# Rank sums, dense weights and softmax passes moved from VectorE to TensorE and ScalarE in a fused embedding kernel

## The edit

Sums over ranks (`found`, `flat`, the dense counts) become bf16 matmuls that accumulate in PSUM, with `ident_bf`, `times_nk` and `times_rank` as one operand. The dense weight is formed as one exponential of a sum of two scores, split into three bf16 parts, instead of a product of two exponentials. The causal mask is added by a matmul; the softmax's subtraction, its scaling and the spreading of weights over heads are done by ScalarE. `DENSE` is 1, so heads, gathers and tiles are the same in number. The three lists of steps are different ones. Cut to its core:

```diff
-TURN_V = """D T M D H L H A D D T M D M L D L T D D D M T D H D M T A T M L D T H M A M M
-            T M A M L L T M L M T L M K K K L K K L M T L K K T K T K K T K T K L T K K T K"""
-TURN_A = """K T H T D T D H D M H D M M A K M H T M T K A L T D D M M T D K M T M A K M M
-            L T M L M T L L K K K K D A T T M T K K M T L T T K D D L K D K T D L K L L L L"""
-TURN_P = """K H D H T K D D D M T D M D K M D T D D H D H D T K M K A M T A D T M M T M A
-            M M T A M T K M M M K T L T L T L K T M T K K L T L L L L K K L K T K T L K L L"""
+TURN_V = """L M T L A L D M L H T M L T D D D M D A D D T D D A L M T T M D L T D A M M T
+            M M T M M M T H M L K K L T K L K K K K T K K T L K H T T K T H K L K M K K T"""
+TURN_A = """H D D H M A T M H D K M T K D H K K D D D D A M D K T T K M D T T M D A M T M
+            M T M A K M M T K M M K T L T T L M T L K L L T T K T L K L L K K L T L L K L"""
+TURN_P = """M H T D D M T H M D H H D K D A K D D D T A D M T M K T D K T D M A M T K K M
+            M K M T A T K M M M M T L L M T L T L L K L T T T L K L K T K L L K K K T L L"""
...
+        bf_state = state_all[:, :].bitcast(BF16)
+        hit = [bf_state[0:T, HITS_AT + q * PAIRS * TOP:HITS_AT + (q + 1) * PAIRS * TOP].rearrange("t (c r) -> t c r", r=TOP)
+               for q in range(2)]
+        same_key = [bf_state[0:T, d * 2 * NK * TOP:(d + 1) * 2 * NK * TOP].rearrange("t (q k r) -> t q k r", q=2, r=TOP)
+                    for d in range(DENSE)]
...
+        s_parts = sb("s_parts", [T, 3, DENSE, 2, NK], BF16)
         ident_bf = sb("ident_bf", [128, 128], BF16)
+        times_nk = sb("times_nk", [128, 128], BF16)
+        times_rank = sb("times_rank", [128, TOP, T], BF16)
...
+        flat = mix_bank[0:T, 0:PAIRS]
+        found = mix_bank[0:T, PAIRS:PAIRS + DENSE * TOP].rearrange("t (d s) -> t d s", d=DENSE)
...
+            g.tensor_copy(causal_bf[:, :], W('causal'))
+            g.tensor_scalar(times_nk[:, :], ident, float(NK), None, ALU.mult).then_inc(setup_g, 1)
             g.wait_ge(setup_g, 2)
+            for r in range(TOP):
+                ins = g.tensor_scalar(times_rank[:, r, :], W('ident')[:, 0:T], float(TOP - r), None, ALU.mult)
+            ins.then_inc(setup_g, 1)
+            g.wait_ge(setup_g, 3)
...
-                hit4 = hit[:, :, :].rearrange("t (h s) r -> t h s r", h=RH)
                 for q in range(2):
-                    if q == 1:
-                        v.wait_ge(*key_v.at(b, "found0"))
-                    v.tensor_tensor(hit[:, :, :], fa[:, q, 0:GP].unsqueeze(2).to_broadcast([T, GP, TOP]),
-                                    W('iota16')[0:T].unsqueeze(1).to_broadcast([T, GP, TOP]),
+                    hit4 = hit[q].rearrange("t (h s) r -> t h s r", h=H)
+                    v.tensor_tensor(hit[q], fa[:, q, :].unsqueeze(2).to_broadcast([T, PAIRS, TOP]),
+                                    W('iota16')[0:T].unsqueeze(1).to_broadcast([T, PAIRS, TOP]),
                                     ALU.is_equal).then_inc(*key_v.of(f"hit{q}"))
                     v.wait_ge(*key_v.at(b, f"hit{q}"))
-                    v.tensor_tensor(hit4, hit4, topf[:, q, 0:RH, :].unsqueeze(2).to_broadcast([T, RH, TOP, TOP]),
+                    v.tensor_tensor(hit4, hit4, topf[:, q, :, :].unsqueeze(2).to_broadcast([T, H, TOP, TOP]),
                                     ALU.mult).then_inc(*key_v.of(f"pick{q}"))
-                    v.wait_ge(*key_v.at(b, f"pick{q}"))
-                    v.tensor_reduce(found[:, q, :], hit[:, :, :], AX.X, ALU.add).then_inc(*key_v.of(f"found{q}"))
-                    yield
-
-                v.wait_ge(*key_v.at(b, "found1"))
-                v.scalar_tensor_tensor(out=flat[:, :], in0=found[:, 1, :], scalar=float(NK), in1=found[:, 0, :],
-                                       op0=ALU.mult, op1=ALU.add).then_inc(*key_v.of("flat"))
-                v.wait_ge(*key_v.at(b, "flat"))
-                v.tensor_tensor(vals[:, 0, 0:GP], flat[:, :], W('head_base')[0:T], ALU.add).then_inc(*key_v.of("rows_f"))
+                    yield
+
+                v.wait_ge(*key_v.at(b, "pick1"))
+                v.wait_ge(*key_p.at(b, "flat"))
+                v.tensor_copy(topf[:, 0, RH:H, :], found).then_inc(*key_v.of("found"))
+                v.tensor_tensor(vals[:, 0, 0:GP], flat[:, 0:GP], W('head_base')[0:T], ALU.add).then_inc(*key_v.of("rows_f"))
...
-                v.wait_ge(*key_p.at(b, "wts_turn"))
-                if not first(b, 2):
-                    v.wait_ge(*sum_p.at(b - 2, f"c{len(CHUNKS) - 1}"))
-                v.tensor_tensor(spread[:, p, :, :], wide_bank[:, 0:T].unsqueeze(2).to_broadcast([PAIRS, T, H]),
-                                W('own_head').unsqueeze(1).to_broadcast([PAIRS, T, H]),
-                                ALU.mult).then_inc(*key_v.of("spread"))
...
-                v.wait_ge(*den_a.at(b, "e01"))
-                v.tensor_scalar(e1n[:, :, :], e01[:, 1:2, :].to_broadcast([T, 2, NK]), wrec[:, RH:H], None,
-                                ALU.mult).then_inc(*den_v.of("e1n"))
-                e0 = e01[:, 0, :].rearrange("t (g k) -> t g k", g=2)
-                v.tensor_copy(e_parts[:, :, 1, :], e0).then_inc(*den_v.of("hi"))
+                v.wait_ge(*den_a.at(b, "s"))
+                part = [s_parts[:, c, :, :, :].rearrange("t d q k -> t q d k") for c in range(3)]
+                v.tensor_copy(part[0], own_sims[:, :, :, :]).then_inc(*den_v.of("hi"))
                 v.wait_ge(*den_v.at(b, "hi"))
-                v.tensor_tensor(e_rest, e0, e_parts[:, :, 1, :], ALU.subtract).then_inc(*den_v.of("rest"))
+                v.tensor_tensor(own_sims[:, :, :, :], own_sims[:, :, :, :], part[0], ALU.subtract).then_inc(*den_v.of("rest"))
                 v.wait_ge(*den_v.at(b, "rest"))
-                v.tensor_copy(e_parts[:, :, 2, :], e_rest).then_inc(*den_v.of("mid"))
+                v.tensor_copy(part[1], own_sims[:, :, :, :]).then_inc(*den_v.of("mid"))
                 v.wait_ge(*den_v.at(b, "mid"))
-                v.tensor_tensor(e_rest, e_rest, e_parts[:, :, 2, :],
-                                ALU.subtract).then_inc(*den_v.of("last"))
+                v.tensor_tensor(own_sims[:, :, :, :], own_sims[:, :, :, :], part[1], ALU.subtract).then_inc(*den_v.of("last"))
                 v.wait_ge(*den_v.at(b, "last"))
-                v.tensor_copy(e_parts[:, :, 3, :], e_rest).then_inc(*den_v.of("lo"))
-                v.tensor_tensor(same_rank, fa[:, 0, GP:PAIRS].unsqueeze(1).to_broadcast([T, TOP, TOP]),
-                                W('iota16')[0:T].unsqueeze(2).to_broadcast([T, TOP, TOP]),
-                                ALU.is_equal).then_inc(*den_v.of("same_rank"))
-                v.tensor_scalar(rank_w[:, 1, :], W('iota16')[0:T], -1.0, float(TOP), ALU.mult, ALU.add)
-                v.wait_ge(*den_v.at(b, "same_rank"))
-                v.tensor_reduce(rank_w[:, 0, :], same_rank, AX.X, ALU.add).then_inc(*den_v.of("count"))
-                yield
-                v.wait_ge(*den_v.at(b, "count"))
-                v.tensor_tensor(same_key, topf[:, :, RH, :].unsqueeze(2).to_broadcast([T, 2, NK, TOP]),
-                                W('iota64')[0:T].unsqueeze(1).unsqueeze(3).to_broadcast([T, 2, NK, TOP]),
-                                ALU.is_equal).then_inc(*den_v.of("same_key"))
-                yield
-                v.wait_ge(*den_v.at(b, "same_key"))
-                v.tensor_tensor(same_key, same_key, rank_w.unsqueeze(2).to_broadcast([T, 2, NK, TOP]),
-                                ALU.mult).then_inc(*den_v.of("ranked"))
-                yield
-                v.wait_ge(*den_v.at(b, "ranked"))
-                v.tensor_reduce(counts[:, :, :], same_key, AX.X, ALU.add).then_inc(*den_v.of("counts"))
-                yield
-
-                v.wait_ge(*den_a.at(b, "turned"))
-                if not first(b):
-                    v.wait_ge(*den_p.at(b - 1, "sum"))
-                for u in range(UNITS):
-                    both = row_bank[u % 2][:, 0:2 * UNIT * T].rearrange("p (s n t) -> p s n t", s=2, n=UNIT)
-                    part = dense_w[:, UNIT * u:UNIT * u + UNIT, :]
-                    v.wait_ge(*den_p.at(b, f"unit{u}"))
-                    v.scalar_tensor_tensor(out=part, in0=both[:, 0], scalar=float(TOP),
-                                           in1=e1T[:, :].unsqueeze(1).to_broadcast([128, UNIT, T]),
-                                           op0=ALU.is_gt, op1=ALU.mult).then_inc(*den_v.of(f"e1_{u}"))
-                    v.wait_ge(*den_v.at(b, f"e1_{u}"))
-                    v.tensor_tensor(part, part, both[:, 1], ALU.mult).then_inc(*den_v.of(f"w{u}"))
-                    if u % 2 == 1:
-                        yield
+                v.tensor_copy(part[2], own_sims[:, :, :, :]).then_inc(*den_v.of("lo"))
+                yield
+                v.wait_ge(*key_v.at(b, "found"))
+                for d in range(DENSE):
```

(191 more changed lines are left out.)

116 lines of the change are left out of this document (55 added, 61 removed).

## The program it belongs to

```python
q = (x @ Wq_pk).reshape(b, n, P, HEADS, DIM_KEY).transpose(2, 0, 1, 3, 4)
sim = jnp.einsum('pbnhd,pkhd->pbnhk', q, pk_keys)
scores, idx = jax.lax.top_k(sim, PK_TOPK)                 # 16 of 64, for each of 8 heads
index = (idx[0][..., :, None] + idx[1][..., None, :] * NUM_KEYS)
score = (scores[0][..., :, None] + scores[1][..., None, :])
final_scores, pk_idx = jax.lax.top_k(score, FINAL_TOPK)   # 16 of 256
final_indices = jnp.take_along_axis(index, pk_idx, axis=-1)
final_scores = jax.nn.softmax(final_scores, axis=-1)
...
k = jnp.einsum('bnhk,bnhkd->bnhd', kv_scores, keys_table[ind])
v = jnp.einsum('bnhk,bnhkd->bnhd', kv_scores, values_table[ind])
sim = jnp.where(causal, jnp.einsum('bihd,bjhd->bhij', q, k), neg)
attn = jax.nn.softmax(sim, axis=-1)
out = jnp.einsum('bhij,bjhd->bhid', attn, v)
```

## Baseline

| | |
|---|---|
| time, median of 3 runs | 8176.17 us (8174.71 to 8177.94) |
| the profiled execution's own time | 8181.59 us |
| its span | 8179.8 us |
| PE busy | 6603.0 us (81%) |
| DVE busy | 6563.5 us (80%) |
| POOL busy | 6057.3 us (74%) |
| ACT busy | 2629.7 us (32%) |
| mean granted TensorE clock | 0.681 |

### Its profile

The page is one execution under the profiler, slowest core; times in us unless marked ns, Lnnn a source line. Parts: engine busy times, 40 slices in busy tenths (PEclk is TensorE's granted clock), DMA queues, the critical chain, the costliest instruction groups (busy, mean ns, idle before and its releaser), DMA issues.

```text
span 8179.8 us, 143521 instructions
## 1 busy us (share of the span) xinstructions
PE 6603.0 (81%) x42008; PEld 5911.4 (72%) x42008; DVE 6563.5 (80%) x22984; ACT 2629.7 (32%) x7114; POOL 6057.3 (74%) x6344
## 2 busy tenths in 40 slices
PE   5888888888888888888888888888888888888875
PEld 4777777777777777777777777777777777777774
DVE  5888878888888888888888878888887888888872
ACT  3333332332332333333323323333333233233230
POOL 1777777777777777777777777777777777777776
PEclk7666666667666666676676676666766766766766
DMA  1222222222222222222222222222222222222221
GB/s 43 54 55 55 55 55 55 54 55 55 54 55 55 54 55 54 56 55 54 55 55 54 55 55 54 55 55 54 55 54 55 55 54 55 55 54 55 55 54 46
DMA packets 233706, 444.10 MB, mean 54 GB/s; under 512 B 118976, under 2 KB 131264, under 8 KB 232640
## 3 DMA queue, kind: packets, MB, share of 16 engines
q0 software_dynamic: 202752, 415.64, 19.4%
q1 hardware_dynamic: 22784, 16.10, 0.9%
q10 hardware_dynamic: 7296, 1.85, 0.1%
HBM read 431.33 MB, written 1.85 MB: 53 GB/s over the span
## 4 chain that ended last, share of the span: by engine, by line
POOL 63%; issue 22%; DVE 7%; PE 6%; ACT 1%; DMA 0%; POOLq 0%; DVEq 0%; SPq 0%; ACTq 0%
POOL G L430 63%; PE head_bank L1072 2%; PE row_bank L1072 1%; PE wide_bank L1072 1%; PE text_bank L1072 1%; DVE state L568 1%; DVE dt L597 0%; PE mix_bank L1072 0%; PE hidden_bank L1072 0%; DVE state L730 0%; DVE dense_w L807 0%; DVE state L726 0%; DVE topi L656 0%; DVE topi L657 0%; DVE left L644 0%
## 5 line engine op out<-in xcount | busy, mean ns | idle before, releaser
L430 POOL DMA_INDIRECT G<-table,rows x6336 | 6047.7, 954 | 2078.2 <-issue 1927.6
L1072 PE MATMUL head_bank<-spread,G 128*128 128x128 f32 x12672 | 1954.1, 322 | 260.0 <-DMA G<-table,rows 257.7
L1072 PEld LDWEIGHTS head_bank<-spread,G 128*128 128x128 f32 x12672 | 1889.0, 238 | 282.3 <-issue 281.0
L1072 PE MATMUL row_bank<-bc_parts,own_row 128*128 128x113 bf16 x4096 | 538.3, 292 | 377.2 <-DVE state L578 280.4
L1072 PEld LDWEIGHTS row_bank<-bc_parts,own_row 128*128 128x128 bf16 x4096 | 365.0, 135 | 543.5 <-DVE state L578 371.0
L1072 PE MATMUL text_bank<-hid,wide 128*128 128x77 f32 x2048 | 401.0, 357 | 349.8 <-ACT hid L909 349.8
L1072 PEld LDWEIGHTS text_bank<-hid,wide 128*128 128x128 f32 x2048 | 355.1, 261 | 396.8 <-ACT hid L909 396.5
L1072 PE MATMUL head_bank<-dense_w,dense_tab 128*128 128x113 f32 x4096 | 606.5, 322 | 0.4 <-issue 0.4
L1072 PEld LDWEIGHTS head_bank<-dense_w,dense_tab 128*128 128x128 f32 x4096 | 602.9, 239 | 1.2 <-issue 1.2
L863 ACT ACTIVATE sq<-cen 128x77 f32<-128x77 f32 x320 | 86.7, 271 | 1580.0 <-DVE cen L498 1576.3
L909 ACT ACTIVATE hid<-hidden_bank,wide 128x77 f32<-128x77 f32 x1024 | 249.0, 327 | 775.7 <-PE hidden_bank L1072 775.0
(11 more groups left out here) (230 smaller groups left out, 12878.6 us busy)
## 6 DMA issues: line engine op xcount, KB each, us to landing
G<-table,rows POOLq DMA_INDIRECT x6336
xin<-patches SPq DMA_DIRECT2D x64, 108.0 KB
wide<-wide_w SPq DMA_DIRECT2D x1, 3761.0 KB, 13.2
tok_i<-tokens SPq DMA_DIRECT2D x64, 38.5 KB
dense_tab<-table SPq DMA_DIRECT2D x2, 1024.0 KB, 21.6
fused<-res ACTq DMA_DIRECT2D x64, 28.2 KB
slim<-slim_w SPq DMA_DIRECT2D x1, 528.5 KB, 15.2
```

What stands on the lines that cost most here:

```text
L430: g.indirect_dma_start(out=G[:, j, :], out_offset=None, in_=table, in_offset=bass.IndirectOffsetOnAxis(ap=rows[:, p, t:t + 1], axis=0)).th ...
L1072: return t.matmul(o, lhsT, rhs, start=start, stop=stop)
```

## On the chip

The kernel now needs 19.7% more time.

| | before | after |
|---|---|---|
| time, median of 4 runs each | 8175.44 us | 9790.42 us (9772.67 to 9800.48) |
| ratio | | 1.1972, 95% interval 1.1958 to 1.1986 |
| span of the profiled execution | 8179.8 us | 9793.1 us |
| mean granted TensorE clock | 0.681 | 0.683 |

The changed kernel is slower by 1615 us, about 25 us for each of the 64 elements. The page after: busy time of the engines, the chain, and two groups, which answer to the earlier trace rows.

What follows compares the result with a forecast made beforehand. The prediction took GpSimd's gathers, left unchanged, to bound the kernel; 8176 us plus 2 us at the first element and 3 us at the last gave 8181 us, range 8166 to 8380.

Steps and rivals of the forecast that it cites:

- GpSimd bounds the kernel before: Gathers on GpSimd, not VectorE, set the time: 6336 at 1.26 us, 124.6 us per element, 7975 us of 8180.
- the VectorE time removed: Products, reductions, softmax passes and spread leave VectorE: 18 to 20 us of 104.4 busy per element, none on the path.
- TensorE goes from 102.9 to 123 us per element: About 150 small bf16 matmuls added per element, some 20 us, bring TensorE to 123 us of 125.
- 150 matmuls at 0.142 us: Matmuls added per element (95 dense, 48 indices, 8 mask), each priced like the row_bank matmuls: some 20 us.
- TensorE would stay below GpSimd: In each turn, fewer waits on VectorE and a somewhat higher clock make room; taken as the likelier case.
- The way named to the slower side: TensorE, 123 us busy, keeps 5 us idle: period 128 us, 8395 us; slower by over 0.2% had chance 0.40.
- The two ends: First element's indices about +2 us; last element's softmax and value product about +3 us.

Runs made afterwards that it cites:

- the better lists: All of the changed work, index sums on TensorE included, under the lists fitted to the work with index sums on VectorE, against the changed kernel: 8813.36 us.
- the fitted run: The changed kernel with the index sums back on VectorE and three lists of steps fitted to that work: 8254.77 us.

## Looking back

### Why the prediction was wrong

The forecast was no change, 8181 us with a range up to 8380 us; the kernel took 9790 us. The main cause is the new order of the steps in the three lists, which fits the work badly, and behind it the sums over ranks for the row numbers, which stand on TensorE in the path to the next gathers. The same changed work under other lists took 8813 us, 977 us less. With these sums returned to VectorE as well, under the same other lists, it took 8255 us, another 559 us less. What is left, 79 us, is the rest of the change with lists fitted to it. The order was tested from the other end too: the old work with only its order replaced by the new one went from 8176 to 9227 us.

That does not make the old order the better one for the changed work. With the sums on VectorE, it took 9172 us under the new lists, 8959 us under the old lists of TensorE and VectorE (ScalarE's had to be fitted to its new steps), and 8255 us under lists fitted to it. An order has to be fitted to its work.

- That GpSimd bounds the kernel before: right, 6336 gathers at 1.26 us. But the margin was not looked for. With half of the gathers left out, the old kernel still took 7978 us, only 3.1 us less per element. Busy shares of 80% on TensorE and VectorE hid this: the idle fifth was waits between engines, and hardly any of it was room.
- That the VectorE time removed (18 to 20 us per element) was not on the path: right for the kernel before, whose chain ran through VectorE for 7% of the span. 18.3 us went, and the kernel got no faster.
- That TensorE goes from 102.9 to 123 us per element: right in size (121.2 us, 7756.5/64, or 18.0 us more). It came out by terms that missed in both directions. 150 matmuls at 0.142 us are 21.3 us, which the forecast rounded to 20. The parts, by groups whose times overlap a little, were the dense units +6.5 us, turning and counts +2.2, the mask +2.3 and the index sums +9.5. The last were taken at 0.142 us each, and the 32 of 128 columns took 0.243.
- That TensorE would stay below GpSimd, since fewer waits on VectorE and a higher clock make room: this step failed. The clock stayed (0.681, then 0.683), and TensorE's idle time rose from 24.6 to 31.8 us per element ((9793.1 - 7756.5)/64) instead of shrinking to 2. With 64 matmuls per element left out of the dense units the kernel still took 9817 us. With the 48 matmuls of the sums for the row numbers back on VectorE it took 9172 us. So it was not TensorE's amount of work alone that set the turn, but the chain of handoffs in the order given.
- The order of the steps was left out of the sum altogether, though the three lists are a part of the change. It should have been a term with a price of its own: replaced alone, with the old work, it cost 1051 us.
- The way named to the slower side, that TensorE's turn grows past the gathers' 124.6 us, had the right direction. But it was sized as busy time plus 5 us of waits, 128 us, and the turn was 152.6 us.
- The two ends: the first gather starts at 177.1 instead of 174.2 us (+2.9, forecast +2). From the last copy of sums to the end it is 28.4 instead of 21.7 us (+6.7, forecast +3). Of that, 4.1 us are the products of the attention with the mask's matmuls behind them (7.47 us in the chain instead of 3.36), which the forecast for the end left out. Both ends are small beside the turns.

The three engines take their instructions in the order of the lists, so a step that is not ready holds all behind it. The runs with only the lists replaced show it. With the old work, ScalarE's wait before the copy of the result went from 8.0 to 778.0 us. With the changed work under the better lists, VectorE's wait for ScalarE's exponentials of the dense stage went from 1056.5 to 498.8 us, and GpSimd's for row numbers from 1751.6 to 758.8 us. TensorE's busy time fell too, from 7756.5 to 7241.6 us with the same instructions, while its mean granted clock was 0.721 instead of 0.683. So 515 of the 982 us by which the span fell are shorter busy time of TensorE, and 467 are less idle time. How much of the 515 us the clock accounts for was not separated. The Trainium skill, page "PSUM — Partial Sum Buffer", section "Engine vs sequencer instructions", says that the queues of ScalarE, VectorE and GpSimd are strict first in, first out, and that TensorE's matmuls keep program order. These traces agree: no other ScalarE step filled the 778.0 us.

What stays open: whether an order exists that brings all of the change to the gathers' pace. Three orders were measured for it (9790, 9312 and 8813 us), and none shows that there is no better one. All of the changed work under the old lists was not run. The attention part was not run by itself, so its share of the last 79 us is not known. Which single step of the new lists comes too early was not isolated. The experiments are single runs; the differences that carry the main reading are 5% and more.

### What to carry to other kernels

In a pipeline whose engines follow fixed lists, a list is a part of the change like any other: run the old work with the new order, and the new work with the old order if it allows it, before judging the work, and give the new work an order fitted to it. Look for the margin of the second bound (here 3.1 us of 125) rather than at busy shares. Work moved off an engine that has no part in the bound gained nothing here. A sum moved to another engine costs its latency there if the next stage waits for it; here the row numbers waited for 9 us of matmuls.

### What the runs showed of the hardware

- A bf16 matmul of 128 columns took 0.243 us of TensorE with a moving operand strided by 32 bytes and 0.121 us with a contiguous one. The strided ones did not gain from a faster clock: 16 of them took 3.88 us at a granted clock of 1.00 and 3.90 us at 0.50, where 32 contiguous ones took 3.63 us at 0.50. VectorE's comparison of 113x2048 with a bf16 output took 2.28 us with contiguous writes and 9.37 us with a stride of 256 bytes. The Trainium skill, page "SBUF — State Buffer", section "Door 1: The DMA port swizzle", says that SBUF has lines of 16 bytes (8 bf16) and that each access that crosses to a new line pays; both pairs of times go with it, though no run here tried a stride inside a line. One layout served one engine and slowed the other: by rank, the matmuls took half as long and VectorE's comparisons four times as long.
- The order of one and the same work moved TensorE's mean granted clock: 0.681 to 0.647 for the old work under the new lists, 0.683 to 0.721 for the changed work under the better ones, 0.696 to 0.758 with the sums on VectorE. It did not follow the busy share of the span, which was 81% in the kernel before at 0.681 and 79% in the fitted run at 0.758. With 64 matmuls per element taken away it was 0.662 instead of 0.683, and of 7.0 us of matmuls gone TensorE's busy time kept 2.7 us.
